# Third expert's weights behind the first rows, later rows sent for from ScalarE's queue

## What was changed

Expert 2's weights move behind the fetches of blocks 0 to 3. The fetches of blocks 4 to 38 leave SyncE's queue for ScalarE's, each issued after ScalarE has copied the block that frees the buffer. The groups of the high down weights change from experts 0-1, 2-6, 7 to 0-1, 2-3, 4-7. VectorE makes the low down part of expert 1 after the last additions of the shared expert. SyncE waits for 12 of the shared down products before expert 3.

```diff
-        D_GROUP = [0, 0, 1, 1, 1, 1, 1, 2]
+        D_GROUP = [0, 0, 1, 1, 2, 2, 2, 2]
...
-        def fetch(sp, b):
-            wait(sp, bt_ready, b - NX + 1)
-            sp.dma_start(xg[:, b % NX, :], xg_dram[b * P:(b + 1) * P, 0:D]).then_inc(bx_in[b % NX], 16)
+        def fetch(engine, b):
+            wait(engine, bt_ready, b - NX + 1)
+            engine.dma_start(xg[:, b % NX, :], xg_dram[b * P:(b + 1) * P, 0:D]).then_inc(bx_in[b % NX], 16)
...
             load_d(sp, 0, 2, 1, d_first)
-            load_expert(2)
             sp.wait_ge(scattered, 16 * 2 * NT)
             for b in range(NX):
                 fetch(sp, b)
+            load_expert(2)
             fetch_tags(sp, 0)
-            fetch(sp, NX)
+            sp.wait_ge(d_ready, 12)
             sp.wait_ge(h2_done, len(BY_VECTOR))
             load_expert(3)
-            fetch(sp, NX + 1)
             fetch_tags(sp, 1)
             sp.wait_ge(d_ready, 16)
             for e in range(4, E):
                 load_expert(e)
-                fetch(sp, NX + e - 2)
-            fetch_tags(sp, 2)
-            for b in range(NX + E - 2, 3 * NX):
-                fetch(sp, b)
+                fetch_tags(sp, e - 2)
             for dst, src in ((wk, wk1), (wv, wv1), (wq[1], wq1), (wo[1], wo1)):
                 sp.dma_start(dst[:, :, :], split(src)).then_inc(attn1_in, 16)
-            for b in range(3 * NX, NB):
-                if b % TAGS == 0:
-                    fetch_tags(sp, b // TAGS)
-                fetch(sp, b)
+            for c in range(E - 2, (NB + TAGS - 1) // TAGS):
+                fetch_tags(sp, c)
...
             copy_rows(0)
+            fetch(act, NX)
             for b in range(NB):
                 silu_rows(b)
                 if b > 0:
                     copy_h(b - 1)
                 if b + 1 < NB:
                     copy_rows(b + 1)
+                if b + 1 + NX < NB:
+                    fetch(act, b + 1 + NX)
             copy_h(NB - 1)
...
             make_d_lo(v, 0)
             add(3, range(2))
-            make_d_lo(v, 1)
             split_rows(0)
             add(3, range(2, 4))
             dve.wait_ge(sh_added, NT)
+            make_d_lo(v, 1)
```

## The computation

```python
logits = x_flat @ gate_w.T                      # 2048 tokens, 8 experts
scores = softmax(logits)
_, topk_ids = top_k(scores, 2)
w = scores * one_hot(topk_ids).sum(axis=1)
gu = einsum('nh,eih->nei', x_flat, experts_gate_up)   # I = 352
g, u = gu[..., :I], gu[..., I:]
expert_out = einsum('nei,ehi->neh', silu(g) * u, experts_down)
out = einsum('neh,ne->nh', expert_out, w)
out = out + sigmoid(x_flat @ shared_gate) * shared_mlp(x_flat)
```

## The kernel as it stood

| what | before |
|---|---|
| TensorE busy, whole span | 448.7 us (96%) |
| VectorE, ScalarE, GpSimd busy | 306.2, 209.7, 236.5 us |
| TensorE busy of 4.00 us from 192, 196, 200, 204 | 4.00, 1.62, 3.74, 4.00 us |
| granted clock in the same four stretches | 1.00, 0.96, 0.61, 1.00 |
| DMA share in the same four stretches | 1.27, 0.86, 1.05, 1.32 |
| TensorE busy of 40.00 us from 300 | 40.00 us |
| TensorE's waits from 170 to 400: the longest | 2.6 us, for block rows |

### Its profile

The page is one execution under the profiler, slowest core; times in us unless marked ns, Lnnn a source line. Parts: engine busy times, 40 slices in busy tenths (PEclk is TensorE's granted clock), DMA queues, the critical chain, the costliest instruction groups (busy, mean ns, idle before and its releaser), DMA issues.

```text
span 466.8 us, 9788 instructions
## 1 busy us (share of the span) xinstructions
PE 448.7 (96%) x3246; PEld 382.9 (82%) x3246; DVE 306.2 (66%) x683; ACT 209.7 (45%) x465; POOL 236.5 (51%) x317
## 2 busy tenths in 40 slices
PE   7999999999999999989999999999998899999997
PEld 6777777677798988989999999999977577777686
DVE  4879986676567256354555455544557679989896
ACT  3555776457714143023333333333323455776752
POOL 5323553116214767729976553333323665757645
PEclk9999999999999999989999999999999999999999
DMA  8999700000001244999923332222118200000105
GB/s 275 383 415 350 140 13 1 1 1 2 0 1 48 97 146 157 307 252 336 277 61 98 103 102 80 82 69 70 35 50 277 81 2 2 0 2 1 47 1 181
DMA packets 47921, 53.07 MB, mean 114 GB/s; under 512 B 15137, under 2 KB 42146, under 8 KB 47618
## 3 DMA queue, kind: packets, MB, share of 16 engines
q1 hardware_dynamic: 39666, 31.73, 24.0%
q0 software_dynamic: 7664, 20.19, 12.8%
q10 hardware_dynamic: 544, 0.52, 0.3%
HBM read 35.32 MB, written 17.12 MB: 112 GB/s over the span
## 4 chain that ended last, share of the span: by engine, by line
PE 78%; DVE 7%; ACT 4%; DMA 4%; issue 3%; POOL 2%; SPq 0%; ACTq 0%; POOLq 0%; DVEq 0%
PE banks L1317 11%; PE banks L347 6%; PE banks L1423 6%; PE banks L325 6%; PE banks L1424 5%; PE banks L1427 5%; PE banks L361 5%; PE banks L314 5%; PE banks L1372 4%; PE banks L336 3%; PE banks L1445 3%; PE banks L1449 3%; PE banks L1446 3%; PE banks L1435 3%; PE banks L1021 2%
## 5 line engine op out<-in xcount | busy, mean ns | idle before, releaser
L1625 DVE TENSOR_TENSOR hgT_lo<-banks,hgT_hi 128x256 fp32r<-128x256 f32 x78 | 24.1, 351 | 56.1 <-ACT hgT_hi L1266 56.1
L1259 ACT ACTIVATE hg<-banks 128x352 f32<-128x352 f32 x39 | 18.1, 465 | 94.5 <-PE banks L1427 94.5
L115 POOL TENSOR_TENSOR rstd<-var,mhalf 128x2 f32<-128x2 f32 x30 | 20.9, 696 | 77.2 <-DVE var L108 77.2
L1423 PE MATMUL banks<-w_hi,xgT_hi 128*128 x156 | 54.7, 351 | 0.2
L515 DVE TENSOR_REDUCE mx<-banks 128x16 f32<-128x1024 f32 x32 | 39.1, 1221 | 21.6 <-PE banks L325 21.4
L1424 PE MATMUL banks<-wd,xgT_hi 128*128 x156 | 50.3, 324 | 0.0
L1149 POOL DMA_INDIRECT expert_rows_in<-xn,slot x32 | 33.5, 1048 | 18.5 <-issue 7.7
L325 PE MATMUL banks<-kvb,qT 64*128 64x256 f32 x256 | 36.3, 401 | 1.9 <-ACT qT L433 0.6
L1427 PE MATMUL banks<-w_hi,xgT_lo 128*128 x156 | 37.6, 322 | 0.0
L125 ACT ACTIVATE xn<-x,shift,rstd 128x256 f32<-128x256 f32 x60 | 32.7, 596 | 8.1 <-POOL shift L117 7.9
L325 PEld LDWEIGHTS banks<-kvb,qT 64*128 64x128 f32 x256 | 22.5, 186 | 12.1 <-issue 8.1
(11 more groups left out here) (274 smaller groups left out, 1271.8 us busy)
## 6 DMA issues: line engine op xcount, KB each, us to landing
w_hi<-in_egu POOLq DMA_DIRECT2D x2, 2816.0 KB, 21.5
wd<-in_egu SPq DMA_DIRECT2D x16, 352.0 KB, 7.8
expert_rows_in<-zeros SPq DMA_DIRECT2D x1, 5304.0 KB, 40.1
xn<-expert_rows_in SPq DMA_DIRECT2D x39, 128.0 KB, 2.2
y_all<-choices_out SPq DMA_DIRECT2D x16, 256.0 KB, 4.9
out_x<-x SPq DMA_DIRECT2D x7, 256.0 KB, 2.3
x<-in_x SPq DMA_DIRECT2D x2, 768.0 KB, 8.1
wd<-in_edown SPq DMA_DIRECT2D x12, 128.0 KB, 7.9
```

Of the source, the lines that this page charges most:

```text
L1423: nc.tensor.matmul(to, xgT_hi[:, c, k, :], hi, start=(k == 0), stop=False)
```

## A guess before measuring

TensorE was taken to set the time from first block to last, so the first block's start counts: 465.7 - 3.9 + 0.7, about 462.5 us, between 461.2 and 464.7.

## On the chip

Change in run time: -0.21%.

The kernel after takes 465.18 us (median of 22 runs, 463.61 to 466.01), the kernel before 465.99 us (22 runs): ratio 0.9979, interval [0.9969, 0.9988]. The change gains 0.81 us, where 3.2 us were forecast. The two recorded executions differ by much more, 463.5 us of span against 466.8, and that has to be explained too: the recorded execution of before took 468.53 us, 2.5 us over that kernel's median.

The account below looks back on a forecast made before the run.

Parts of the forecast that it names:

- 3.9 us for bringing the first rows in time: Start of the blocks: first rows land near 195.5 to 196.5, ahead of 197.5, so the first expert product starts 3.9 us earlier.
- 0.7 us for this second wait: Before the blocks: expert 0's high down weights still hold VectorE's additions and first low part a little; 0.7 us taken off.
- The fetches on ScalarE's queue: In each block of 3.55 us: they cost ScalarE about 0.5 us, inside over 2 us idle, and change nothing.
- the 7 us said: GpSimd: its low parts, then the scatter of the results, move by about 7 us; the 14 result buffers should absorb it.
- The tags: Slower case (slower: 0.04): first tags, behind expert 2's weights, land after VectorE wants them near 205; time about 467 us.
- The line that the forecast called covered: VectorE before the blocks: making expert 1's low part later was called covered as well, with no size of its own.

## Afterwards

### Why the prediction was wrong

The main cause of the small gain: the change takes away the wait for the first rows, and a second wait behind it, of nearly the same length, then sets the start of the blocks. VectorE stands in its program order at expert 0's high down weights until 198.49 us (198.62 before), so it makes the low part of the first rows (each fp32 product is made of high and low parts) only at 200.22, and TensorE stops for 1.67 us in the first block where it had stopped for 2.64 us ahead of it. With that one step of VectorE moved behind the additions, and nothing else, the stop of the first block was gone and the kernel took 463.4 us instead of 464.2. (In every kernel here except the two of the change itself, TensorE waits for the low parts against constants in place of a register's value; that alone brings 0.9 us, and the kernel before with it takes 464.81 us.) With the same step moved but expert 2's weights put back ahead of the rows it took 464.65 us: neither move alone shortens the start much, both together do. The 463.4 us are clear of the 464.81 (ratios to before 0.9941 to 0.9966 against 0.9972 to 0.999), while against the 464.2 us (0.996 to 0.9983) the intervals still overlap by a hair.

The forecast was a gain of 3.2 us, 3.9 us for bringing the first rows in time less 0.7 us for this second wait; measured were 0.81. Both terms were mis-sized:

- **The size of the hole was read from one execution that was not a usual one.** The forecast took 3.9 us: a stop of 2.64 us and the slow products behind it. The recorded execution of before had taken 468.53 us against a median of 465.99, and its granted clock fell to a mean of 0.61 over the 4 us from 200, where 1.00 is the upper level of 2.4 GHz and 0.5 the lower of 1.2 GHz. In a second trace of the kernel before, with the constant waits, the stop is 1.98 us and the clock stays at 1.00; 63 of 64 further executions of before had 0.999 or 1.000 over the span, against 0.995. From where TensorE wants the first rows to the transposes of the third block it is 8.98 us in the first trace and 7.14 us in the second: the term was about 1.84 us too large, 1.18 us of it by the clock. The warning was in the table of times: the profiled execution stood well above the median.
- **The weights that VectorE waits for were taken at 0.7 us; they cost 1.0 to 1.7 us.** The forecast had them hold VectorE's additions and the first low part of the rows "a little", in the belief that they would land sooner once expert 2 was out of the way. The stop that they cause was 1.67 us in the trace of after and 1.01 us in that with constants, where TensorE came to the rows 0.60 us later. Rows of before gave about that size: the weights at 198.62, the addition until 200.35, then a low part of 0.42 us, so 200.8, against a first expert product at 199.0 and some 0.8 us of products that need no low part; that is a stop of about 1.0 us (an estimate). And the weights did not land sooner: from the issue of the last scatter to VectorE's start on them it was 8.04 us before (198.62 - 190.58) and 8.59 us after (198.49 - 189.90). Expert 2's weights now go out at 194.17, while the high parts, issued from 190.88 on, are still in flight. The DMA share fell from 1.27 to 0.90 in the 4 us from 192 and rose from 0.86 to 1.07 in the next four. The Trainium skill, page "DMA: Bandwidth & Descriptors", section "Queues, rings and completion order", says that each DMA engine takes turns between the queues that have work, packet by packet. The two landings do not contradict that: the other queue's load was moved in time and not taken away. No run had that queue empty, so how much of the 6.07 us is due to it stays open.
- **The sum again, with the sizes of these traces (an estimate):** 1.98 us of hole, nothing for the clock, less 1.0 to 1.7 us of new stop, makes 0.3 to 1.0 us. Measured: 0.81 us, and 0.61 us between the kernels before and after that both have constants.
- **What held.** The first rows came in time; the transposes at 196.79 had no wait. The fetches on ScalarE's queue cost nothing that shows: rows land in 2.1 us in the median, and from the third transposes to the last result of VectorE it is 138.3 us before (344.92 - 206.60) and 138.4 us after (342.46 - 204.02). GpSimd's first scatter of results moved even further than the 7 us said, from 241.07 to 254.33 us, and the 14 buffers of results took it up: VectorE never waited for one. The tags came in time; VectorE's first result, at 206.48, waited 0.28 us, for TensorE.
- **What the parts of the change are worth.** Expert 2's weights, the move that the forecast rests on, brought nothing measurable by themselves: with them put back alone the kernel took 464.38 us, with the whole change 464.20 and with none of it 464.81, and the intervals of the ratios to before (0.9951 to 0.9978, 0.996 to 0.9983, 0.9972 to 0.999) overlap. The line that the forecast called covered is the one that counts: with expert 1's low down part put back ahead of the low part of the first rows the kernel took 466.43 us (1.0 to 1.0026), 2.2 us more than with the whole change and more than with none of it. Nine of its 12 executions had a clock of 0.996 over the span, and the three at 1.000 have a median of 464.25 us; where the clock fell is not recorded.
- **What stays open.** ScalarE's queue, the new groups of high parts and the later wait ahead of expert 3 were not put back in any run, so how the 0.6 to 0.8 us divide is not settled. The recorded executions of before and after differ by 3.3 us of span, close to the 3.2 us forecast, but by chance: 1.75 us lie between the point where TensorE wants the first rows and the transposes of the third block, 0.83 us ahead of that and 0.84 us behind VectorE's last result, and what was lost in these two places is not known.

### What to carry to other kernels

Before a wait is taken away, list what the next engines would wait for if it were gone: here the second wait could be read off the trace of before, VectorE's 7.02 us of idle until 198.62, and behind it three operations of about 1 us each (the low down part of expert 0, an addition, the low down part of expert 1) ahead of the low part of the first rows, so that this line was as late as the rows themselves:

```profile
199.56 0.87 DVE L1542 SCALAR_TENSOR_TENSOR x<-banks,rc_sg,x 128x256 f32<-128x256 f32 x2
200.35 1.01 DVE L1000 TENSOR_TENSOR wd<-wd 128x512 fp32r<-128x512 f32 x2
201.40 0.42 DVE L1032 TENSOR_TENSOR xgT_lo<-banks,xgT_hi 128x256 fp32r<-128x256 f32 x1
```

A step that waits for something that isn't needed yet belongs behind the steps that the bottleneck engine needs now. And the size of a stop is read from a trace only after the recorded execution has been held against the median: where it lies above it, look for what that one execution had and the others had not.

### What the runs showed of the hardware that was not expected

- A fall of TensorE's granted clock cost more than the difference between two stops. After an idle of 2.64 us the clock fell, to a mean of 0.61 over the 4 us from 200, where the idle ended at 200.26, and the two transposes and ten products behind it took 2.62 us; after an idle of 1.98 us it kept 1.00 and they took 1.46 us. After idles of 1.83, 1.67, 1.65 and 1.54 us the recorded executions kept 1.00 too. One kernel, with expert 1's low part put back, ran 9 of 12 times at 0.996 over the span (median 466.69 us) and three times at 1.000 (464.25 us); its one trace is of the second kind, so what the first kind did is not shown.
- Constants in place of a register's value in TensorE's waits for the low parts, three in each of the 39 blocks, made the kernel before 0.9 us faster (ratio 0.9981 [0.9972, 0.999]). From the third transposes to VectorE's last result it is 137.6 us with constants (342.98 - 205.34) and 138.3 us with the register (344.92 - 206.60).
